# A graph network's transformer block: residual, both normalisations and row statistics moved into the projection and feed-forward loops

### What is the reference?

```python
residual = h                                   # relu(layernorm(x))
# out: softmax-weighted sums of V over the incoming edges, [3125, 256]
out = out @ Wo_w + Wo_b
out = _layernorm(residual + out, ln1_g, ln1_b)
ffn = gelu(out @ ffn_w1 + ffn_b1, approximate=False) @ ffn_w2 + ffn_b2      # 256 -> 512 -> 256
out = _layernorm(out + ffn, ln2_g, ln2_b)
x = x + out
h = relu(_layernorm(x))                        # input of layer 3
x = x + layer3(h, src, dst)
```

### What does the change do?

- n2 becomes `weighted_means`, which only divides the sums and loads. The residual, `relu(x * rstd + nmr)`, is made by ScalarE inside the loop dO, one tile at a time. Four loads are added (gain and shift of the first normalisation as columns, 0.5 KB each).
- n3 goes. In the feed-forward loop ScalarE's copy to `u` becomes the normalisation itself; VectorE puts gain and shift on while it copies the transposed tile (two instructions per tile in place of one), and makes the residual with `u` * gain and + (shift + b2). m1 adds the two shifts beforehand.
- m2's bn_stats move into the feed-forward loop, behind the last addition of each tile. Its short chain moves to the head of n4.
- GpSimd adds the shift of the second normalisation to X during the feed-forward loop, in one instruction. n4 then multiplies by the gain, adds into X, and makes a3's bn_stats for each group of five tiles. a3 keeps its loads and the short chain.

```diff
         def moments_on_vector(dve, of, st, s_st, s_sq, go):
             v = nc.vector
-            for t in range(NTP):
-                v.bn_stats(st[:, t, :], of[:, t, 0:D]).then_inc(s_st, 1)
-            dve.wait_ge(s_st, NTP)
+            if of is not None:
+                for t in range(NTP):
+                    v.bn_stats(st[:, t, :], of[:, t, 0:D]).then_inc(s_st, 1)
+                dve.wait_ge(s_st, NTP)
...
@@ -623,10 +625,13 @@
                     @block.vector
                     def _(dve):
                         v = nc.vector
+                        if shifts is not None:
+                            a, b = shifts
+                            v.tensor_tensor(a, a, b, ALU.add)
                         if sums is not None:
                             v.tensor_tensor(of[:, 0:NT, :], of[:, 0:NT, :], sums[:, 0:NT, 0:D], ALU.add).then_inc(s_a, 1)
                             dve.wait_ge(s_a, 1)
-                        moments_on_vector(dve, of, st, s_st, s_sq, Link(dve, s_ch))
+                        moments_on_vector(dve, of if stats is None else None, st, s_st, s_sq, Link(dve, s_ch))
 
                     @block.scalar
                     def _(act):
...
+        def weighted_means(loads):
+
             with ExitStack() as c:
-                s_n, s_ch, s_m, s_g, s_l = (sem(c, tag + n) for n in "n ch m g l".split())
+                s_ch, s_l = sem(c, "mean_ch"), sem(c, "mean_l")
                 with nc.Block() as block:
-                    if loads:
-                        @block.sync
-                        def _(sp):
-                            for place, from_ in loads:
-                                sp.dma_start(place, from_).then_inc(s_l, 16)
-                            sp.wait_ge(s_l, 16 * len(loads))
-
+                    @block.sync
+                    def _(sp):
+                        for place, from_ in loads:
+                            sp.dma_start(place, from_).then_inc(s_l, 16)
+                        sp.wait_ge(s_l, 16 * len(loads))
+
+                    @block.vector
+                    def _(dve):
+                        divide_by_weights(dve, s_ch, 1e-8, 0.0)
+
+        def normalise_into_x(gain, st):
+
+            cuts = [(t, min(t + 5, NTP)) for t in range(0, NTP, 5)]
+            with ExitStack() as c:
+                s_n, s_ch, s_m, s_x, s_st, s_sq = (sem(c, "n4" + n) for n in "n ch m x st sq".split())
+                with nc.Block() as block:
                     @block.scalar
                     def _(act):
+                        act.wait_ge(s_sq, 1)
+                        nc.scalar.activation(rstd[:, :], rstd[:, :], ACT.Sqrt).then_inc(s_sq, 1)
+                        act.wait_ge(s_ch, NORM)
                         for t in range(NTP):
-                            nc.scalar.activation(to[:, t, 0:D], of[:, t, 0:D], func, bias=nmr[:, t:t + 1],
+                            nc.scalar.activation(table[:, t, :], table[:, t, :], ACT.Identity, bias=nmr[:, t:t + 1],
                                                  scale=rstd[:, t:t + 1]).then_inc(s_n, 1)
 
                     @block.vector
                     def _(dve):
-                        v = nc.vector
-                        if divide_sums:
-                            divide_by_weights(dve, s_ch, 1e-8, 0.0)
-                        if gain is not None:
-                            for i, (a, b) in enumerate(cuts):
-                                wide = [NP, b - a, D]
-                                dve.wait_ge(s_n, b)
-                                v.tensor_tensor(to[:, a:b, :], to[:, a:b, :], gain[0:NP, :].unsqueeze(1).to_broadcast(wide),
-                                                ALU.mult).then_inc(s_m, 1)
-                                dve.wait_ge(s_m, i + 1)
-                                v.tensor_tensor(to[:, a:b, :], to[:, a:b, :], shift[0:NP, :].unsqueeze(1).to_broadcast(wide),
-                                                ALU.add).then_inc(s_g, 1)
-                                if total is not None:
-                                    dve.wait_ge(s_g, i + 1)
-                                    v.tensor_tensor(total[:, a:b, :], total[:, a:b, :], to[:, a:b, :], ALU.add)
-
-        def feed_forward(w1, w2, b1, b2):
+                        v, go = nc.vector, Link(dve, s_ch)
+                        moments_on_vector(dve, None, st, s_st, s_sq, go)
+                        assert go.n == NORM
+                        for i, (a, b) in enumerate(cuts):
+                            dve.wait_ge(s_n, b)
+                            v.tensor_tensor(table[:, a:b, :], table[:, a:b, :],
+                                            gain[0:NP, :].unsqueeze(1).to_broadcast([NP, b - a, D]), ALU.mult).then_inc(s_m, 1)
+                            dve.wait_ge(s_m, i + 1)
+                            v.tensor_tensor(X[:, a:b, :], X[:, a:b, :], table[:, a:b, :], ALU.add).then_inc(s_x, 1)
+                            dve.wait_ge(s_x, i + 1)
+                            for t in range(a, b):
+                                v.bn_stats(x_stats[:, t, :], X[:, t, :]).then_inc(s_st, 1)
+
+        def feed_forward(w1, w2, b1, gain, both_shifts, columns, x_shift, st):
 
             F = 4
             with ExitStack() as c:
                 uT = sb(c, "uT", [P, 2, 2, NP])
                 gT = sb(c, "gT", [P, 2, F, NP])
                 u = sb(c, "u", [NP, 2, D])
+                s_v, s_st = sem(c, "ff_v"), sem(c, "ff_st")
                 pT = [ps(c, f"ffT{s}", [P, 2, 256]) for s in range(2)]
                 pH = [ps(c, f"ffH{s}", [P, F, P]) for s in range(2)]
                 pO = [ps(c, f"ffO{s}", [P, 512]) for s in range(2)]
@@ -1577,8 +1588,10 @@
                         with act.Fori(0, NTP // 2) as it:
                             for s in range(2):
                                 act.wait_ge(s_t[s], it + 1)
-                                nc.scalar.activation(u[:, s, :], table[:, bass.ds(it * 2 + s, 1), :].rearrange("p t f -> p (t f)"),
-                                                     ACT.Copy).then_inc(s_u[s], 1)
+                                act.wait_ge(s_v, it * 2 + (s + 1))
+                                at = bass.ds(it * 2 + s, 1)
+                                nc.scalar.activation(u[:, s, :], table[:, at, :].rearrange("p t f -> p (t f)"), ACT.Identity,
+                                                     bias=nmr[:, at], scale=rstd[:, at]).then_inc(s_u[s], 1)
                             for s in range(2):
                                 act.wait_ge(s_h[s], it + 2)
                                 act.wait_ge(s_o[s], it + 1)
@@ -1591,19 +1604,37 @@
                         for s in range(2):
                             dve.sem_inc(s_c[s], 1)
                             dve.sem_inc(s_a[s], 1)
+                        dve.sem_inc(s_v, 2)
                         with dve.Fori(0, NTP // 2) as it:
                             for s in range(2):
                                 dve.wait_ge(s_t[s], it + 2)
                                 dve.wait_ge(s_h[s], it + 1)
-                                nc.vector.tensor_copy(uT[:, s, :, :], pT[s][:, :, 0:NP]).then_inc(s_c[s], 1)
+                                for k in range(2):
+                                    ins = nc.vector.tensor_scalar(uT[:, s, k, :], pT[s][:, k, 0:NP], columns[:, k:k + 1],
+                                                                  columns[:, 2 + k:3 + k], ALU.mult, ALU.add)
+                                ins.then_inc(s_c[s], 1)
                             for s in range(2):
-                                at = table[:, bass.ds(it * 2 + s, 1), :]
-                                nc.vector.tensor_tensor(at, at, b2[0:NP, :].unsqueeze(1), ALU.add).then_inc(s_b, 1)
+                                at = table[:, bass.ds(it * 2 + s, 1), :].rearrange("p t f -> p (t f)")
+                                dve.wait_ge(s_u[s], it + 1)
+                                nc.vector.tensor_tensor(at, u[:, s, :], gain[0:NP, :], ALU.mult).then_inc(s_v, 1)
+                            for s in range(2):
+                                at = table[:, bass.ds(it * 2 + s, 1), :].rearrange("p t f -> p (t f)")
+                                dve.wait_ge(s_v, it * 2 + (s + 3))
+                                nc.vector.tensor_tensor(at, at, both_shifts[0:NP, :], ALU.add).then_inc(s_b, 1)
                             for s in range(2):
                                 dve.wait_ge(s_o[s], it + 2)
                                 dve.wait_ge(s_b, it * 2 + (s + 1))
                                 at = table[:, bass.ds(it * 2 + s, 1), :]
                                 nc.vector.tensor_tensor(at, at, pO[s][0:NP, 0:D].unsqueeze(1), ALU.add).then_inc(s_a[s], 1)
+                                dve.wait_ge(s_a[s], it + 2)
+                                at = bass.ds(it * 2 + s, 1)
+                                nc.vector.bn_stats(st[:, at, :].rearrange("p t f -> p (t f)"),
```

(63 more changed lines are left out.)

### What does the profiler show before the change?

The page is one execution under the profiler, slowest core; times in us unless marked ns, Lnnn a source line. Parts: engine busy times, 40 slices in busy tenths (PEclk is TensorE's granted clock), DMA queues, the critical chain, the costliest instruction groups (busy, mean ns, idle before and its releaser), DMA issues. The chain is left out here.

```text
span 3773.1 us, 53612 instructions
## 1 busy us (share of the span) xinstructions
PE 2393.7 (63%) x9836; PEld 1670.6 (44%) x9837; DVE 2052.6 (54%) x4671; ACT 1335.6 (35%) x3167; POOL 2192.1 (58%) x1878
## 2 busy tenths in 40 slices
PE   1666666666609555555577777776749367777775
PEld 0444444444404333434345555554538245555553
DVE  5444444444443343333458888888772536555556
ACT  0322222222203000000135554555446356666653
POOL 1288888888810677777336666666300057777760
PEclk9976666666659778787688887888779677776776
DMA  6277777777656333333346666666500045555561
GB/s 213 58 102 102 104 102 101 102 104 102 88 157 258 120 104 104 104 104 104 63 155 190 184 187 180 194 187 188 122 23 0 21 133 134 134 136 134 134 122 45
DMA packets 268746, 462.07 MB, mean 122 GB/s; under 512 B 50659, under 2 KB 186989, under 8 KB 265310
## 3 DMA queue, kind: packets, MB, share of 16 engines
q0 software_dynamic: 149504, 310.86, 39.2%
q1 hardware_dynamic: 117534, 148.89, 12.8%
q10 hardware_dynamic: 1600, 1.28, 0.1%
HBM read 343.48 MB, written 117.38 MB: 122 GB/s over the span
## 5 line engine op out<-in xcount | busy, mean ns | idle before, releaser
L1018 POOL DMA_INDIRECT partial<-msg,idx x464 | 750.6, 1618 | 237.9 <-ACT msg L1000 112.1
L1231 POOL DMA_INDIRECT t3rows<-wh_table,t3idx x464 | 483.8, 1043 | 388.2 <-DVE t3idx L1471 244.8
L1231 POOL DMA_INDIRECT t2rows<-kv_table,t2idx x464 | 490.3, 1057 | 364.8 <-issue 171.6
L1071 POOL DMA_INDIRECT g1msg<-rel_table,g1idx x464 | 441.8, 952 | 324.6 <-DVE g1idx L1108 183.4
L1084 PE MATMUL g1pM<-g1msg,g1oh 128*128 128x256 f32 x928 | 335.1, 524 | 270.5 <-DMA g1msg<-rel_table,g1idx 223.5
L981 PE MATMUL pE<-table,join 128*128 x928 | 410.1, 613 | 107.2 <-ACT join L994 105.0
L1084 PEld LDWEIGHTS g1pM<-g1msg,g1oh 128*128 128x128 f32 x928 | 230.3, 260 | 375.4 <-issue 207.6
L1271 PE MATMUL t3pM<-t3rows,t3oh 128*128 128x264 f32 x928 | 348.7, 539 | 43.1 <-DVE t3rows L1415 42.8
L981 PEld LDWEIGHTS pE<-table,join 128*128 128x128 f32 x928 | 235.2, 296 | 238.7 <-issue 218.0
L1271 PE MATMUL t2pM<-t2rows,t2oh 128*128 128x264 f32 x928 | 302.0, 481 | 48.0 <-DVE t2rows L1415 31.7
L974 PE MATMUL pJ<-same,ohw 128*128 128x128 f32 x928 | 180.3, 354 | 183.3 <-DVE ohw L947 182.0
(11 more groups left out here) (355 smaller groups left out, 4800.6 us busy)
## 6 DMA issues: line engine op xcount, KB each, us to landing
bs<-src_seq SPq DMA_DIRECT2D x116, 256.0 KB
rel_table<-ry SPq DMA_DIRECT2D x26, 1024.0 KB
t2bl<-ldst_seq SPq DMA_DIRECT2D x116, 128.0 KB
t3bl<-ldst_seq SPq DMA_DIRECT2D x116, 128.0 KB, 3.2
partial<-acc SPq DMA_DIRECT2D x4, 3328.0 KB
part<-partial SPq DMA_DIRECT2D x4, 3200.0 KB
partial<-msg,idx POOLq DMA_INDIRECT x464, 3.8
g1msg<-rel_table,g1idx POOLq DMA_INDIRECT x464
```

Source lines behind the costliest of these rows:

```text
L1018: nc.gpsimd.indirect_dma_start(partial, bass.IndirectOffsetOnAxis(ap=idx[:, q % R0, i:i + 1], axis=0), msg[:, q % R0, i, :], None, compute ...
L1071: nc.gpsimd.indirect_dma_start(msg[:, q, i, :], None, rel_table, bass.IndirectOffsetOnAxis(ap=idx[:, q, i:i + 1], axis=0)).then_inc(filled ...
L1231: nc.gpsimd.indirect_dma_start(rows[:, k, i, :], None, table_of, bass.IndirectOffsetOnAxis(ap=idx[:, k, i:i + 1], axis=0)).then_inc(gather ...
```

### What were the times without the change?

| what | us |
|---|---|
| median of 3 runs | 3777.76 (3775.63 to 3778.02) |
| the profiled execution: time, span | 3775.08, 3773.1 |
| n2: ScalarE's 26 residual tiles | 2739.41 to 2752.29 |
| n2: VectorE's division of the sums | 2739.43 to 2748.40 |
| n2: SyncE issues its loads (four of them, of b1, take 1.98) | 2739.38 to 2746.41 |
| dO, 13 pairs of tiles | 2753.5 to 2792.6 |
| m1 | 2793.6 to 2804.5 |
| n3 | 2805.7 to 2824.3 |
| feed forward, 13 pairs of tiles, one pair every 8.46 | 2825.7 to 2939.2 |
| m2 | 2940.3 to 2951.2 |
| n4 | 2952.8 to 2979.1 |
| a3 (its loads are issued until 2982.96) | 2980.8 to 2991.7 |

### What happened to the run time?

The kernel now needs 0.56% less time.

The changed kernel takes 3757.7 us (median of 4 runs, 3753.5 to 3763.8) against 3777.89 us before (4 runs); the ratio is 0.9944, 95% interval 0.9932 to 0.9956. That is 20.2 us less. The forecast was 25.8 us less, and 3757.7 lies in its range.

A forecast was written before the change was run, and what follows sets the result against it. It took the kernel as a row of blocks with barriers between, each costing its slowest engine; -19.8 - 9.4 - 5.6 + 0.9 + 0.6 + 0.35 + 6 + 1.2 = -25.8 us gave 3752 us, range 3744 to 3761.

The forecast's parts named there:

- The separate pass for the first normalisation: Between the row statistics and the feed-forward loop: 21.2 us go, one barrier of about 1.4 stays, -19.8 us.
- The pass of the second statistics: After the feed-forward loop's last addition: 8.59 us of bn_stats and one barrier go, about 4.2 of 13.6 stay, -9.4 us.
- the third: Third statistics pass, ahead of layer 3: bn_stats go, but the block's loads end only at about 2986, -5.6 rather than -8.6 us.
- taking the residual out of the first stage gives nothing: Stage dividing the edge sums: loads moved data until 2751, and four more loads end it at about 2753, +0.9 us.
- the feed-forward loop: Bound by TensorE, waiting for VectorE's copy of the transposed tile: 0.4 to 0.5 us more per pair, +6 over 13.
- GpSimd's addition is hidden in the loop: In the feed-forward loop: GpSimd's addition of the shift to X was claimed hidden, with no term in the sum.
- The loop's own chain: Feed-forward loop, ScalarE and VectorE: 0.4 to 0.5 us per pair; holding TensorE up over 2.5 would eat the gain.
- Statistics ahead of the next copy: Feed-forward loop: the second tile's bn_stats stands ahead of VectorE's copy of the transposed tile, about 0.33 us per pair.
- Two copies of 128 columns: Feed-forward loop: two half copies of the transposed tile take some 0.07 us longer per pair.

### Why was the prediction right in its direction and 5.6 us off?

**The main cause of the gain is the stage between the row statistics and the feed-forward loop.** The separate pass for the first normalisation is gone: 21.25 us shrank to 1.96. With only this normalisation moved into the loop, the stages from the division of the edge sums to layer 3's edge loop, below called the block, took 290.5 us against 303.8, that is 13.3 of the 15.3 to 15.8 us that the whole change takes off them. The pass of the second statistics gave 9.6 more, the third 5.6. These were forecast as -19.8, -9.4 and -5.6 us, from gaps in the timeline: a block between barriers costs its slowest engine. The forecast that taking the residual out of the first stage gives nothing, as the loads end it, held too: that stage took 14.2 us against 14.05.

**The step that failed is the feed-forward loop, forecast at +6 us and measured at +17.2.** Two terms of it were wrong.

- "GpSimd's addition is hidden in the loop" was wrong. GpSimd's one instruction took 14.3 us at the loop's start, and VectorE's first instruction with two operands in SBUF waited 9.4 us for its end. With the addition left out, the loop took 126.15 us in place of 130.7; cut into 26 instructions, 126.06, though GpSimd then worked 19.1 us. It costs 4.5 us: 1.9 of the wait reach the next pair, and 2.6 come from TensorE, whose granted clock was 0.52 (mostly 1.2 GHz) while it worked on the second pair in the changed kernel and 1.00 (2.4 GHz) without the addition. In the changed kernel the clock had been 1.00 at the end of the first pair and fell when TensorE had stood idle for 2.2 us behind the wait. The Trainium skill, "SBUF — State Buffer", section "SBUF: two separate sides", says that the pair of ports shared by VectorE and GpSimd is "an **exclusive lock**, not a bandwidth split" when VectorE reads two operands in SBUF and GpSimd reads SBUF. This case agrees: 9.8 us for an instruction of 0.42, and copies from PSUM undisturbed beside it. One VectorE instruction of 2.6 us left with the cut addition shows that short pieces make such waits short, not absent.
- The loop's own chain was under-sized, +0.87 us per pair where 0.4 to 0.5 was forecast. Statistics ahead of the next copy cost 0.56 to 0.58 and not 0.33: I took the spacing of independent instructions, but this one waits for the addition it follows, and the copy comes only when it has ended. Two copies of 128 columns cost 0.30 more than one of 256 and not 0.07: an instruction of either width takes about 0.4 us (404 and 420 ns), so halving the width saved nothing. (The half ones also multiply and add where the whole one copies; the two effects weren't separated.) With the normalisation but without the statistics a pair took 8.77 us, with both 9.33, before 8.46; over 13 pairs +0.87 is 11.3 us. With GpSimd's 4.5 that is 15.8 of the 17.2; the rest lies mostly in the first pair, which took 12.1 us in place of 9.5 even without the addition, as its matmuls ran longer at the lower clock.

**Something outside the changed stages gave 5 us back.** Layer 3's edge loop, with the same code, took 724.8 us against 729.9. The change removes 48 computing instructions from ScalarE's program and 27 from VectorE's ahead of that loop, and so moves the loops' places. In the kernel before, ScalarE waited 3.1 to 3.9 us at each of the five branches back to the loop's start, for nothing but its own next instruction, and the instruction queue carried 64 packets in the stretch; in the changed kernel that wait is 0.20 us and the packets are 43. That place is the cause was shown on a kernel with the first normalisation alone moved: 26 idle ScalarE instructions in an idle stretch brought the five waits back, the packets from 39 to 64, the stretch from 715.5 to 732.9 us and the kernel from 0.9926 to 0.9978 of the time of the kernel before (3747.4 and 3765.8 us). The Trainium skill, "Runtime: NRT & Kernel Launch", section "Instruction fetch mechanics", says that a taken branch whose target is outside the window of code at hand has to fetch it before going on; the waits between the branch and the loop's first instruction and the packet counts agree with it. The changed kernel has such a wait of its own, on VectorE: 1.5 to 2.5 us per turn, ahead of the thirteenth of its instructions behind the branch, its register and waiting instructions counted. With 24 idle instructions added to VectorE's program it was gone, and the stretch took 717.8 us in place of 724.8. The kernel's times (0.9942 against 0.9941 of the kernel before) don't show that gain, and how the places of several engines add up is left open.

So the sum of -25.8 came out at about -20 through two misses of opposite sign: 10 us lost in the block, 5 us given by moved code. That the time fell into the forecast's range is luck: the block alone gave 15.3 to 15.8 us, which would have been about 3762 us, just outside 3744 to 3761. What the change does beyond the first normalisation is worth only 2.0 to 2.5 us in the block (290.5 against 288.0 and 288.5). Against the kernel with that alone it saves 9.5 + 6.0 us in the statistics passes and 1.0 in layer 3's projection, and spends 7.9 on statistics in the loop (118.24 to 126.15), 4.5 on GpSimd, 0.7 to 0.9 in the output projection and 1.2 in the last normalisation.

### What carries over to other kernels?

Price work that moves into a loop at the point of the loop's chain where it stands: an instruction put between the last use of one turn and the first of the next is paid in full with its write-to-read wait, 13 times here, and an instruction of half the width is not half as long. A long GpSimd instruction beside VectorE is not free even where GpSimd is idle; cut it, or put it beside work that reads PSUM, as the copies that ran undisturbed beside it here did. And when a change adds or removes tens of instructions ahead of a long loop, compare the loop's own time and the instruction queue's packets in both traces before crediting the change with the whole difference.

### What did the runs show of the hardware that was not expected?

- A VectorE tensor_tensor on SBUF, 128x256, took 9.8 us beside one GpSimd tensor_tensor of 14.3 us on SBUF, and with GpSimd's work in 26 pieces at most 2.6 us, median 0.42.
- A loop whose code is the same took 715.5, 717.8, 724.8, 729.9 or 732.9 us by where it lay in the engines' programs, with 39, 38, 43, 64 and 64 packets in the instruction queue; 26 idle instructions made the kernel 18 us slower. Three kernels with the same ScalarE and VectorE code took 721.9 to 725.0 us, so 3 us of such a difference can be scatter.
- From the branch back to a loop's start to the engine's next instruction it was 0.20 us on ScalarE or, with the loop elsewhere in its program, 3.1 to 3.9; on VectorE it was 2.7 to 3.5 us in all eight traces.
- Two tensor_scalar of 128 columns out of PSUM start 0.33 us apart, and one copy of 256 columns takes 0.42 us.
